# Attention: the order of the maxima pieces and the score banks within a chunk, on one core of Trainium2

## The diff under test

In the loop over a chunk's four positions the piece is issued before the bank of transposed scores, where it was issued after it. A chunk that was `s0 p0 s1 p1 s2 p2 s3 p3` is `p0 s0 p1 s1 p2 s2 p3 s3`, and a chunk of two banks, `s0 p0 s1 p1 p2 p3`, is `p0 s0 p1 s1 p2 p3`. The products of values and the `turn` stay ahead of both. No other engine's program is changed.

```diff
                 for j in range(4):
+                    if ahead:
+                        piece(grp, j)
                     if j < len(banks):
                         scores_T(c, *banks[j])
-                    if ahead:
-                        piece(grp, j)
```

## The computation

```python
qkv = x @ w_qkv                     # (2, 1024, 3*512)
q, k, v = ...                       # (2, 1024, 16, 32) each
scores = einsum('bqhd,bkhd->bhqk', q / sqrt(32), k)
scores = where(causal_mask, scores, NEG)
attn = softmax(scores, axis=-1)
out = einsum('bhqk,bkhd->bqhd', attn, v).reshape(b, s, 512)
x = layernorm(x + out @ w_out)
x = layernorm(x + experts(x))       # router, top 4 of 32, shared expert
```

## Where the time went without the edit

| what | value |
|---|---|
| median of 3 runs | 1264.31 us (1261.78 to 1265.57) |
| the profiled execution's own time, and its span | 1264.69 us, 1263.0 us |
| busy in the whole span: PE, PEld, DVE, ACT, POOL | 82%, 59%, 50%, 40%, 42% |
| from 260 to 330 us, inside attention, busy: PE, PEld, DVE, ACT, POOL | 66.90, 36.16, 42.23, 33.46, 22.65 us of 70 |
| granted TensorE clock from 260 to 330 us | 0.98 of full speed |
| pieces (L589) | 384, from 164.5 to 508.1 us |
| turns (L597) between 190 and 500 us | 28 |

### Its profile

The page is one execution under the profiler, slowest core; times in us unless marked ns, Lnnn a source line. Parts: engine busy times, 40 slices in busy tenths (PEclk is TensorE's granted clock), DMA queues, the critical chain, the costliest instruction groups (busy, mean ns, idle before and its releaser), DMA issues. The chain is left out here.

```text
span 1263.0 us, 19742 instructions
## 1 busy us (share of the span) xinstructions
PE 1032.8 (82%) x5066; PEld 748.2 (59%) x5067; DVE 637.2 (50%) x1263; ACT 500.5 (40%) x934; POOL 526.0 (42%) x451
## 2 busy tenths in 40 slices
PE   6999769999999999899248949999999999996000
PEld 5777545554555455478136838787778778884000
DVE  3333275665666565167674414444443444444587
ACT  2121004554554544522322415556465555552111
POOL 4000103324434332332037774557575674432774
PEclk9999958999999999989658979999999999998555
DMA  9333472566666664440549885676676676433786
GB/s 320 115 115 116 145 190 73 155 172 164 170 172 172 173 165 128 133 159 1 224 151 358 309 308 202 230 264 240 225 256 208 251 261 253 156 112 114 228 299 223
DMA packets 105765, 243.36 MB, mean 193 GB/s; under 512 B 23792, under 2 KB 24048, under 8 KB 101488
## 3 DMA queue, kind: packets, MB, share of 16 engines
q1 hardware_dynamic: 89856, 157.29, 39.4%
q0 software_dynamic: 15856, 85.47, 19.2%
HBM read 140.59 MB, written 97.65 MB: 189 GB/s over the span
## 5 line engine op out<-in xcount | busy, mean ns | idle before, releaser
L1158 POOL TENSOR_TENSOR expert_w_lo<-w_raw,expert_w_hi 128x3072 fp32r<-128x3072 f32 x31 | 211.4, 6821 | 159.4 <-ACT expert_w_hi L1236 159.3
L566 DVE TENSOR_REDUCE mx<-ps_s 128x1 f32<-128x512 f32 (+3 forms) x384 | 197.0, 551 | 117.5 <-PE ps_s L589 90.2
L523 ACT ACTIVATE probs<-ps_st 128x512 f32<-128x512 f32 (+1 forms) x320 | 156.5, 551 | 179.3 <-PE ps_st L609 179.1
L105 PE MATMUL ps_gu<-expert_w_hi,xT_hi 128*128 (+1 forms) x384 | 153.2, 399 | 10.4 <-DVE xT_lo L1307 7.6
L464 POOL TENSOR_SCALAR_AFFINE_SELECT probs<-probs 128x256 f32<-128x256 f32 x128 | 51.0, 406 | 259.9 <-ACT probs L523 258.2
L589 PE MATMUL ps_s<-ks,qs 96*128 96x512 f32 (+3 forms) x384 | 143.2, 397 | 16.2 <-DVE mx L558 15.1
L1313 DVE TENSOR_SCALAR gu<-ps_gu 128x512 f32<-128x512 f32 x96 | 66.3, 690 | 176.0 <-PE ps_gu L105 176.0
L105 PE MATMUL ps_gu<-expert_w_hi,xT_lo 128*128 (+1 forms) x384 | 151.9, 396 | 0.0
L105 PE MATMUL ps_gu<-expert_w_lo,xT_hi 128*128 (+1 forms) x384 | 151.3, 394 | 0.0
L630 PE MATMUL ps_o<-probs,vs 128*64 128x512 f32 (+3 forms) x768 | 148.9, 510 | 0.0
L609 PE MATMUL ps_st<-qs,ks 97*128 97x512 f32 (+3 forms) x384 | 136.8, 394 | 1.3 <-ACT probs L523 1.3
(11 more groups left out here) (189 smaller groups left out, 1854.5 us busy)
## 6 DMA issues: line engine op xcount, KB each, us to landing
w_raw<-in_weights_dram POOLq DMA_DIRECT2D x30, 1536.0 KB, 7.0
xs<-zeros SPq DMA_DIRECT2D x32, 784.0 KB
xt<-xs SPq DMA_DIRECT2D x98, 256.0 KB, 2.8
ys<-y SPq DMA_DIRECT2D x96, 256.0 KB, 2.2
qs<-q_hi SPq DMA_DIRECT2D x64, 128.0 KB, 3.2
ks<-k_hi SPq DMA_DIRECT2D x64, 128.0 KB, 3.4
w_raw<-in_weights_dram SPq DMA_DIRECT2D x3, 1536.0 KB, 16.6
ys<-zeros_e POOLq DMA_DIRECT2D x9, 512.0 KB, 7.3
```

Source lines behind the costliest of these rows:

```text
L105: mm = pe.matmul(out, l, r, start=(first and n == 0), stop=(last and n == len(pairs) - 1))
L523: act.activation(probs[x][k % 3][:, lo:lo + n], ps_st[u % 3][:, 0:n], ACT.Exp).then_inc(exp_done, 1)
L566: dve.tensor_reduce(out, ps_s[n % 3][:, 0:w], AX.X, ALU.max).then_inc(s_taken, 1)
L1158: pool.tensor_tensor(w_lo[:, slot[q]], w_raw[q % RAW][:], f32(w_hi[:, slot[q]]), ALU.subtract).then_inc(w_low, 1)
```

## On the chip

New time over old: 1.0045, so close to no change.

The new order takes 1269.1 us (median of 7 runs, 1267.95 to 1270.03) where the old one took 1262.71 us beside it (7 runs, 1261.28 to 1265.57): a ratio of 1.0045, 95% interval 1.0033 to 1.0058, or 5.7 us more (4.2 to 7.3); the bare medians lie 6.4 us apart. It is slower. The profiled execution of the new order took 1268.83 us, its span is 1267.2 us.

What follows compares the result with a forecast made beforehand. TensorE was taken to set the attention's pace, held at the turn and at piece 2. A 10.0 us cost less half of an at most 3.4 us return left 8.3 us more: 1272 us, range 1264 to 1279 us.

Steps and rivals of the forecast that it cites:

- The price of the longer chain: After each turn, piece 2 comes later: 0.46 us in 15 chunks k = 0, 0.22 us in 14 chunks k = 3, 10.0 us.
- no slack: Chain of turn, first scores bank, its exponent, negated row, piece 2: already waited on, 27 times with 6.2 us in all.
- The other chunks do the same work in another order: Chunks other than k = 0 and k = 3: same work reordered, no such wait, so no cost.
- What comes back: In k = 2, pieces end 0.24 us earlier, so maxima may be ready earlier: at most 3.4 us, half counted.
- the sum, 8.3 us: Whole kernel: the 10.0 us cost less half of the at most 3.4 us return leaves 8.3 us more.
- The way to a faster kernel: Turn freed by a VectorE reduction, about 0.6 us in 14 chunks or more: about 1260 us; faster by over 0.3%, 0.09.

## Afterwards

### Why the prediction was right, and where its sum was not

Main cause. The new order is slower (5.7 us, 4.2 to 7.3) because behind each transposition of a head's maxima TensorE's third piece waits longer until ScalarE has emptied the PSUM bank that both use. That row copy stands in ScalarE's queue behind the exponent of the first bank of scores, which the change puts one piece later. The waits rose from 6.5 to 17.1 us in the attention, and with the row copied ahead of the exponent they were gone and the new order took 1263.86 us, the time of the old one (ratio 1.000, 0.9985 to 1.0014). The old order with the same edit took 1262.77 us, so with the row out of the way the order makes no difference clear of noise.

In what follows a chunk's undisturbed length is the least that the trace shows for its kind, and the time above it, summed over the 85 chunks from the third to the 87th, is called held: 294.6 us undisturbed and 18.7 us held in the old order, 307.1 and 8.5 us in the new.

- **The price of the longer chain, forecast at 10.0 us: right.** It was taken as 0.46 us for a chunk k = 0 (one piece and one bank) and 0.22 us for a chunk k = 3 (one piece). The trace has 0.72 in place of about 0.24 us, and 0.46 in place of 0.21 us, 10.6 us over all. With the new order in these chunks alone their least lengths rose by 0.52 and 0.13 us, 9.1 us for 14 chunks of each. The chain was said to have no slack; in k = 3 it had some: copying the row first in the old order shortened an undisturbed chunk k = 0 by 0.20 us and a chunk k = 3 by nothing.
- **"The other chunks do the same work in another order": not quite.** Undisturbed, each of k = 1, 2 and 4 became 0.06 to 0.08 us longer, about 3 us in all. They now end on a bank of scores and not on a masked piece, and in k = 2, the one read here, the way to the first product of values is longer. In the old order, the end of an undisturbed chunk k = 2, from the last bank on, is

```profile
242.58 0.34 PE L609 MATMUL ps_st<-qs,ks 97*128 97x384 f32 x1
...
242.76 0.39 PE L589 MATMUL ps_s<-ks,qs 96*128 96x512 f32 x1
...
242.99 0.23 PE L592 MATMUL ps_s<-mask,ident_b 128*128 128x128 bf16 x1
...
243.15 1.94 PE L630 MATMUL ps_o<-probs,vs 128*64 128x512 f32 x8
```

and in the new order, from the last piece on,

```profile
245.90 0.40 PE L589 MATMUL ps_s<-ks,qs 96*128 96x512 f32 x1
...
246.14 0.23 PE L592 MATMUL ps_s<-mask,ident_b 128*128 128x128 bf16 x1
...
246.18 0.42 PE L609 MATMUL ps_st<-qs,ks 97*128 97x384 f32 x1
...
246.53 1.94 PE L630 MATMUL ps_o<-probs,vs 128*64 128x512 f32 x8
```

  0.57 us and 0.63 us for the same three matmuls. Alone, the new order in these four kinds of chunk cost nothing that could be measured (ratio 1.0005, 0.9991 to 1.0018).
- **What comes back, forecast at 1.7 us of at most 3.4 us: the step that failed.** It was to come from pieces that end one bank earlier ahead of the turn of k = 3, so that the turn gets its maxima sooner. The maxima are indeed ready sooner, 0.78 and not 0.40 us ahead of an undisturbed turn, but such a turn shows the same gap of 0.81 us in both orders, so that brings nothing. What came back, 10.2 us in the two traces, has other sources, and about 7.8 us of it lie in the chunks k = 3. In the old order 8 of 14 turns of k = 3 had a gap of 1.70 to 3.01 us, as VectorE, ahead of its last three reductions, waited for the DMA with the softmax denominators; in four of them, those of 1.70 us, that wait was short (0.35 to 0.82 us), and the combination of the maxima then ended only with a multiplication on GpSimd that ran beside it. With TensorE slower the denominators come in time, and two such gaps were left. Another 1.2 us came back in k = 0, where the combination ran beside GpSimd without any DMA wait, and 1.1 us in k = 4, where the granted clock was 0.50 of full speed behind one gap and not two. So a second limit, VectorE's way to the maxima, gives and takes with TensorE's pace: with the row copied first, the undisturbed time of the new order fell by 14.7 us and the held time rose by 11.3 us.
- **So the sum, 8.3 us, was near in part by luck.** The price is 12.5 us undisturbed, not 10.0; the return by the two traces is 10.2 us, not 1.7. They leave 2.3 us in these chunks of the profiled pair, in which the old order was 2 us above its median; by all runs the difference is 5.7 us (4.2 to 7.3), which 8.3 us lies outside. The time, 1269.1 us, lies in the range of 1264 to 1279 us, which was wide enough for both errors.
- **The way to a faster kernel, a turn freed by a whole reduction: not seen.** The undisturbed turn gained nothing.

The Trainium skill, in "Perfetto Trace Analysis", section "Optimization Strategy", says that the same gap coming back on the engine that ought to be saturated can mean too little room in SBUF or PSUM for the next tile. The trace agrees here: the gap of 0.72 or 0.46 us comes 28 times, always at the one bank that the pieces share with the turned maxima. No run here gave the maxima a bank of their own, so what that would bring is not shown.

Open. The new order in k = 0 and k = 3 alone cost 2.4 us (0.8 to 4.2), in the other kinds alone 0.6 us (-1.1 to 2.3), in all kinds at once 5.7 us (4.2 to 7.3). That fits with held time that can be used up: with k = 0 and k = 3 changed only 7.9 us of it was left, and with all changed 8.5 us, so the other chunks' 3 us then show. This rests on one trace of each and was not tested by itself. Nor was it isolated what sets the pace of the denominators, or how much of the held time is theirs and how much is the combination's beside GpSimd: moving the reciprocals changed both. With the reciprocals taken later the old order was 4.2 us faster by the medians and the two orders were 6.5 us apart, where 8 to 11 us was expected, since the wait had in part moved to the next head's reductions; that this is the reason is argued from one trace of each.

### What to carry to other kernels

Before two members of an interleaved stream are exchanged, look for the one that has to wait for a copy by another engine, and count what stands ahead of that copy in the other engine's queue: here a wait of some 0.24 us grew to 0.72 us by a piece put ahead of the exponent and a bank put behind the wait. Price the return as carefully as the cost: gaps that come in some rounds of a loop and not in others point to a second limit, which can give back part of a loss and take back part of a gain. Then read each such gap by itself, since here they had three causes: a DMA, another engine's operation beside VectorE's, and the clock.

### What the runs showed of the hardware

The 2 KB DMA of the denominators landed 1.9 us after its issue by the median, but between 1.7 and 3.7 us in the old order; this is nearly as long as a whole chunk k = 2 (3.95 us), while the undisturbed chunks of each kind repeat within 0.03 us. Of the old order's eight held turns of k = 3 only three waited for a transfer of more than 2.0 us (3.44, 3.71 and 2.42 us); in the other five it took 1.9 to 2.0 us and was issued too late to be there in time. Why the old kernel's time differs from run to run (1258.4 to 1267.4 us) is not shown, since only one of its runs was traced.

VectorE's combination of 128x4 maxima took 0.16 us with no GpSimd operation beside it, and up to 1.20 us where GpSimd's 96x512 multiplication of 1.27 us had begun before it; in all 28 such cases it ended 0.02 us behind GpSimd.

Behind gaps of 2.42 and 3.01 us at a turn TensorE's granted clock was 0.50 of full speed (1.2 GHz) for 3.4 us (311.8 to 315.2 us and 489.3 to 492.7 us in the old order). The eight matmuls of values at 312.87 us, behind the first of these gaps, took 2.85 us; the same eight of a later pair, at 422.46 us and a granted clock of 1.00, took 1.73 us.
